# A graph network on one core: the first pass over source rows taken out, and every level's node rows stored and read back

### Which function is being tuned?

```python
x = layernorm(x + L0(x))      # attention over the edges into a node: softmax, then a sum
x = layernorm(x + L1(x))      # 3 sage layers: mean of x[src] over edges, two products, layernorm, relu, residual
x = layernorm(x + L2(x))      # 2 message rounds: segment_sum of messages, then a GRU cell
x = layernorm(x + L3(x))      # edge MLP, mean over edges, plus x @ Wn
# one sage layer
agg = segment_sum(x[edge_src], edge_dst) * inv_deg
h = relu(layer_norm(agg @ w_l[i] + b_l[i] + x @ w_r[i])); x = h + residual
# one message round
msg = concat([hv[src], hv[dst], he]) @ W_msg[t] + b_msg[t]
hv = gru_cell(segment_sum(msg, dst), hv, ...)
```

### What does the change do?

The stage "src" is gone. The node stream, now split into four chains ("first" beside d0, "third" beside d1 and d2, "gru" beside d3, "last" beside d4 and d5), handles all 98 tiles in each chain. After each level it turns its rows, copies them out and stores them in a table that has edge slots first and all nodes behind. Between chains the state goes to memory (levels 1, 3, 4, 5) and is loaded again. An edge whose source has no slot gathers from the node part, at row SLOTS + source. X, Y and rows_o have four node buffers where they had two, used by alternate batches. The scatter that builds the map from node to slot moved beside the first half of d0, its gather beside the second half.

```diff
-        ("src", TE, chain + saves),
...
-    STEP = {"src": (1, 2), "d0": (1, 2), "d1": (2, 1), "d2": (2, 1), "d3": (2, 1), "d4": (2, 1), "d5": (1, 1),
-            "d6": (1, 0)}
+    CHAINS = {
+        "first": ["turned_in", "x_in"] + norm(0) + save(1) + sage(0) + save(2) + sage(1) + save(3),
+        "third": sage(2) + norm(4) + save(4),
+        "gru": gru(0) + save(5),
+        "last": gru(1) + ["summed"] + norm(5) + save(6) + norm(6) + save(7),
+    }
+    CHAIN_OF = {"d0": "first", "d1": "third", "d2": "third", "d3": "gru", "d4": "last", "d5": "last"}
+    BATCHES = {"d0": (8, 9), "d1": (4, 4), "d2": (4, 5), "d3": (8, 9), "d4": (4, 4), "d5": (4, 5), "d6": (0, 0)}
+    LEAD = {"d0": 6, "d1": 4, "d2": 3, "d3": 4, "d4": 5, "d5": 4, "d6": 0}
...
-    ROUNDS = {"src": 10, "d0": 9, "d1": 3, "d2": 3, "d3": 4, "d4": 4, "d5": 5, "d6": 5, "nodes": 9}
+    ROUNDS = {"d0": 9, "d1": 3, "d2": 3, "d3": 4, "d4": 4, "d5": 5, "d6": 5,
+              "first": 4, "third": 3, "gru": 2, "last": 4}
...
-        table = {l: dram(f"table{l}", (2 * SLOTS, D)) for l in range(1, 7)}
+        table = {l: dram(f"table{l}", (SLOTS + TM * TILE, D)) for l in range(1, 7)}
+        node_state = {l: dram(f"node_state{l}", (TM * P, COLS)) for l in (1, 3, 4, 5)}
...
+            n_edge = (ROUNDS[ph] - 1) * len(pairs) + 1
+            per_batch = ROUNDS[CHAIN_OF[ph]] if batches else 0
+            n_node = (per_batch - 1) * batches + 1 if batches else 0
+            lead = LEAD[ph] / n_node if n_node and isinstance(t, int) and t == 0 else 0.0
+            order = sorted([(lead + (1 - lead) * (i + 0.5) / n_edge, 0, i) for i in range(n_edge)]
+                           + [((i + 0.6) / n_node, 1, i) for i in range(n_node)])
...
# TensorE
+            def third_chain(ph, t):
+                bs = node_bufs(t)
+                for b in bs:
+                    wait_loaded(pe, ph, t, b)
+                sage_layer(ph, t, bs, 2, [], False)
+                yield
+                norm_of(ph, t, bs, 4, [(wc["wfc"], Y), (centre[:, :], X)], ["added2"])
+                yield
+                turn_out(ph, t, bs, X, "any", 4, "normed4")
+                yield
+
+            def gru_chain(ph, t):
+                bs = node_bufs(t)
+                for b in bs:
+                    wait_loaded(pe, ph, t, b)
+                wait_last_batch(pe, ph, "rows_out5", t, bs[-1])
+                gates(ph, t, bs, 0, X, [], False)
+                yield
+                turn_out(ph, t, bs, Y, "any", 5, "hidden0")
+                yield
...
-            each_step(pe, "src", lambda t, bs: chain("src", t, bs, "any", True), nodes_of("src"))
...
# the slots' second part
-            v.tensor_scalar(idf2[:, :], g("slot1"), float(SLOTS), None, ALU.add).then_inc(ids_ready, 1)
+            v.tensor_scalar(idf2[:, :], g("src_of"), float(SLOTS + 1), None, ALU.add).then_inc(ids_ready, 1)
...
# SyncE
+            def load_nodes(ph, at):
+                chain = CHAIN_OF[EDGES[ph]]
+                for b in node_bufs(at):
+                    n = node_tile(ph, at, b % M)
+                    if chain == "first":
+                        from_, used = row_groups(a["x"], n)
+                        dma(rows[b][0:used, :], from_).then_inc(rows_loaded[b % M], 16)
+                    else:
+                        states = {"third": [(1, X), (3, Y)], "gru": [(4, X)], "last": [(4, X), (5, Y)]}[chain]
+                        for l, buf in states:
+                            dma(buf[b][:, :], node_state[l][bass.ds(n * P, P), :]).then_inc(loaded[b], 16)
...
+            def gru_chain(ph, at):
+                load_next_batch(ph, at)
+                yield
+                store_state(ph, at, 5, Y, "hidden0")
+                store_rows(ph, at, 5, 0)
+                yield
```

More of the change, by code:

```diff
@@ L39 @@
 OUTSIDE = 1 << 20
+ZEROS = 5
 def build(nc, a, out):
@@ L76, in build @@
     ]
-    STEP = {"src": (1, 2), "d0": (1, 2), "d1": (2, 1), "d2": (2, 1), "d3": (2, 1), "d4": (2, 1), "d5": (1, 1),
-            "d6": (1, 0)}
-    NODES = {ph: f"nodes_{ph}" for ph, (_, batches) in STEP.items() if batches}
-    node_batch, n = {}, 0
-    for ph, node_ph in NODES.items():
[L84 to L89, removed]
+    CHAINS = {
[7 more added lines that the diff above has]
+    LEAD = {"d0": 6, "d1": 4, "d2": 3, "d3": 4, "d4": 5, "d5": 4, "d6": 0}
+    OUTS = {"first": 3, "third": 1, "gru": 1, "last": 2}
+    STATES_IN = {"first": 0, "third": 2, "gru": 1, "last": 2}
+    STATES_OUT = {"first": 2, "third": 1, "gru": 1, "last": 0}
+    STEPS = (TE - 1) // B
+    assert TE == STEPS * B + 1 and STEPS >= 3
+    NODES = {ph: f"nodes_{ph}" for ph in CHAIN_OF}
+    EDGES = {node_ph: ph for ph, node_ph in NODES.items()}
+    first_batch, total_batches, n = {}, {}, {}
+    for ph, node_ph in NODES.items():
+        chain = CHAIN_OF[ph]
+        first_batch[node_ph] = n.get(chain, 0)
+        total_batches[node_ph] = BATCHES[ph][0] * (STEPS - 1) + BATCHES[ph][1]
+        n[chain] = first_batch[node_ph] + total_batches[node_ph]
+        PHASES.append((node_ph, M * total_batches[node_ph], CHAINS[chain]))
+    assert all(M * batches == TM for batches in n.values())
     is_nodes = lambda ph: ph.startswith("nodes_")
-    NODE_INC = 4
     tiles_of = {ph: tiles for ph, tiles, _ in PHASES}
@@ L176, in ring @@
             tiles = [sb(f"{name}{b}", [P, cols], dt) for b in range(edge + node)]
-            return tiles[:edge] * (B // edge) + tiles[edge:]
-        rows, rows_o, X, Y = (ring(n, B, M) for n in ("rows", "rows_o", "X", "Y"))
+            return tiles[:edge] * (B // edge) + tiles[edge:] * (2 * M // max(node, 1))
+        rows = ring("rows", B, M)
+        rows_o, X, Y = (ring(n, B, 2 * M) for n in ("rows_o", "X", "Y"))
         Z, R, W = (ring(n, M, M) for n in "ZRW")
@@ L277, in build, with pairs_of, next_pair, batches_of @@
         block = ctx.enter_context(nc.Block())
[L280 to L288, removed]
+        def pairs_of(t):
+            pairs = [(t, range(0, 2)), (t, range(2, B))]
+            if isinstance(t, int) and t == TE - 1 - B:
+                pairs.append((TE - 1, range(0, 1)))
+            return pairs
+        def next_pair(at, bs):
+            if bs == range(0, 2):
+                return at, range(2, B)
+            if isinstance(at, int) and at == TE - 1 - B:
+                return TE - 1, range(0, 1)
+            return None if bs == range(0, 1) else (at + B, range(0, 2))
+        def batches_of(ph, t):
+            return BATCHES[ph][isinstance(t, int) and t == TE - 1 - B]
+        def take_turns(ph, t, edge_rounds, node_rounds, fresh):
+            pairs, batches = pairs_of(t), batches_of(ph, t)
             fresh()
@@ L292, in take_turns @@
             node = (None for j in range(batches) for _ in node_rounds((t, j)))
[L294 to L298, removed]
+            n_edge = (ROUNDS[ph] - 1) * len(pairs) + 1
[4 more added lines that the diff above has]
+                           + [((i + 0.6) / n_node, 1, i) for i in range(n_node)])
             for _, nodes, i in order:
-                stream, count, rounds = (node, n_node, ROUNDS["nodes"]) if nodes else (edge, n_edge, ROUNDS[ph])
+                stream, count, rounds = (node, n_node, per_batch) if nodes else (edge, n_edge, ROUNDS[ph])
                 next(stream)
@@ L339, in wait, with wait_last_batch @@
                                                       + turn[ph, stage] * pair_size(t) + b % 2 + 1))
+        def wait_last_batch(eng, ph, stage, at, b):
+            k = kind(ph, stage)
+            first = isinstance(at[0], int) and at == (0, 0)
+            if not (first and base[ph, k] == 0):
+                v = base[ph, k] + (turn[ph, stage] - turns[ph, k]) * M + b % M + 1
+                eng.wait_ge(S[k], base[ph, k] if first else node_place(ph, at, M * turns[ph, k]) + v)
         def wait_before(eng, ph, stage, t, b, back=B):
@@ L686, in _, with first_chain @@
             act.wait_ge(prep_dve, 3)
[L688 to L694, removed]
+            def first_chain(ph, t):
+                bs = node_bufs(t)
+                for b in bs:
+                    wait_node_kept(act, ph, t, b)
+                    wait(act, ph, "turned_in", t, b)
+                    fn(X[b][:, :], PA[b][:, :], ACT.Copy).then_inc(sem_of(ph, "x_in"), 1)
@@ L702, in chain, with gru_chain, last_chain @@
                 yield
[L703 to L706, removed]
+                rows_out(ph, t, bs, 4, 0)
+                yield
+            def gru_chain(ph, t):
+                bs = node_bufs(t)
+                gates(ph, t, bs, 0, False)
+                yield
+                rows_out(ph, t, bs, 5, 0)
+                yield
+            def last_chain(ph, t):
+                bs = node_bufs(t)
+                gates(ph, t, bs, 1, False)
+                yield
@@ L1162, in is_last @@
-            def is_last(ph, at):
-                return isinstance(at[0], int) and first_node(ph, at) == (TM - M) * TILE
-            def load_nodes(first):
```

(44 more changed lines are left out.)

470 lines of the change are left out of this document (272 added, 198 removed).

### What does the profiler show before the change?

One profiled execution on the slowest core, in us unless ns is written; L12 is line 12 of the kernel. 1 busy time (PEld: TensorE's weight loads), 2 busy tenths in 40 slices (PEclk: granted clock), 3 DMA queues, 4 the chain that ended last, 5 costly groups with the idle time before them and its releaser, 6 DMA issues.

```text
span 5671.0 us, 55660 instructions
## 1 busy us (share of the span) xinstructions
PE 4345.6 (77%) x11277; PEld 1902.0 (34%) x11277; DVE 3604.2 (64%) x5457; ACT 2793.6 (49%) x4071; POOL 2530.1 (45%) x2763
## 2 busy tenths in 40 slices
PE   3998898987767677777878889877777878777554
PEld 1333343333323232323333333333333333333221
DVE  2656565666676767666868667566565666656553
ACT  1666666665555555554445555533344444442111
POOL 4542333207765555107737456333304232127776
PEclk8999999998988888888999999988888989898666
DMA  2111111111212121214425435233212232212220
GB/s 38 51 56 45 51 49 51 45 50 48 73 46 69 46 69 46 59 34 136 142 87 146 123 111 165 78 81 83 76 54 74 65 87 60 73 51 72 59 60 26
DMA packets 533070, 401.82 MB, mean 71 GB/s; under 512 B 359965, under 2 KB 362564, under 8 KB 532845
## 3 DMA queue, kind: packets, MB, share of 16 engines
q1 hardware_dynamic: 453620, 334.36, 19.3%
q0 software_dynamic: 76800, 64.99, 5.7%
q10 hardware_dynamic: 2444, 0.54, 0.0%
HBM read 229.96 MB, written 170.78 MB: 71 GB/s over the span
## 4 chain that ended last, share of the span: by engine, by line
PE 53%; DVE 20%; issue 12%; POOL 6%; ACT 6%; SPq 1%; DVEq 0%; DMA 0%; ACTq 0%; POOLq 0%
PE PA L441 23%; PE PB L432 14%; PE PB L441 7%; PE PA L465 4%; POOL out L1494 3%; POOL rows L1481 3%; DVE DN L966 2%; DVE AG L966 2%; PE PB L426 2%; DVE EF L966 2%; DVE R L905 2%; DVE Z L879 2%; ACT R L661 2%; DVE Z L886 1%; DVE X L879 1%
## 5 line engine op out<-in xcount | busy, mean ns | idle before, releaser
L432 PE MATMUL PB<-R,mean_block 128*128 128x512 f32 x2022 | 1064.3, 642 | 145.1 <-ACT R L659 127.0
L1429 POOL DMA_INDIRECT rows<-table,gi x1000 | 976.8, 977 | 382.6 <-issue 280.5
L659 ACT ACTIVATE R<-PA,bcent 128x512 f32<-128x512 f32 x1011 | 685.7, 687 | 923.9 <-PE PA L441 918.2
L879 DVE SCALAR_TENSOR_TENSOR X<-PA,bcent,R 128x512 f32<-128x512 f32 x567 | 418.8, 749 | 779.8 <-ACT R L661 764.7
L661 ACT ACTIVATE R<-PB,eps 128x512 f32<-128x512 f32 x1011 | 694.9, 687 | 393.7 <-PE PB L432 393.7
L441 PE MATMUL PA<-Y,wcentred 128*128 128x512 f32 x938 | 532.7, 668 | 259.6 <-DVE Y L897 183.0
L1429 POOL DMA_INDIRECT rows<-in_x,gi x600 | 611.7, 1020 | 213.5 <-issue 171.4
L432 PEld LDWEIGHTS PB<-R,mean_block 128*128 128x128 f32 x2022 | 340.6, 197 | 841.3 <-issue 613.7
L1381 POOL COPY gi<-src_slot 128x8 int32 (+1 forms) x125 | 31.1, 249 | 1196.1 <-PE PA L418 604.2
L879 DVE SCALAR_TENSOR_TENSOR Z<-PA,bcent,R 128x512 f32<-128x512 f32 x444 | 331.3, 746 | 299.2 <-ACT R L661 297.6
L905 DVE SCALAR_TENSOR_TENSOR R<-PA,bias,R 128x512 f32<-128x512 f32 x296 | 218.3, 749 | 435.7 <-PE PA L465 302.9
(11 more groups left out here) (206 smaller groups left out, 7291.9 us busy)
## 6 DMA issues: line engine op xcount, KB each, us to landing
table<-rows_o SPq DMA_DIRECT2D x150, 256.0 KB
table<-rows_o SPq DMA_DIRECT2D x300, 128.0 KB
X<-state SPq DMA_DIRECT2D x125, 256.0 KB
SAME<-same_d SPq DMA_DIRECT2D x125, 256.0 KB
DEG<-inv_degree_d SPq DMA_DIRECT2D x100, 256.0 KB
rows<-in_x SPq DMA_DIRECT2D x98, 256.0 KB, 3.1
out<-rows_o SPq DMA_DIRECT2D x98, 256.0 KB, 2.5
state<-X SPq DMA_DIRECT2D x75, 256.0 KB
```

The costliest lines, as they stand in the source:

```text
L432: mm(PB[b][:, :], mean_block[:, :], R[b][:, :], start=True, stop=True)\
L659: lambda b: fn(R[b][:, :], PA[b][:, :], ACT.Square, bias=bcent[:, c:c + 1]))
L879: v.scalar_tensor_tensor(dst[b][:, :], PA[b][:, :], bcent[:, c:c + 1], R[b][:, :], ALU.add, ALU.mult)\
L1429: g.indirect_dma_start(to[b][:, c * D:c * D + D], None, from_, column_of(gi[b], 8 * k + j))\
```

### How fast was the old version?

| | |
|---|---|
| median of 3 runs | 5674.42 us |
| the profiled execution's own time | 5672.83 us |
| its span | 5671.0 us |
| PE busy (matmul) | 4345.6 us, 77% |
| DVE busy | 3604.2 us, 64% |
| ACT busy | 2793.6 us, 49% |
| POOL busy | 2530.1 us, 45% |
| mean granted TensorE clock | 0.894 |
| bytes by DMA | 401.82 MB, mean 71 GB/s |
| chain that ended last, by engine | PE 53%, DVE 20%, issue 12%, POOL 6%, ACT 6% |

### What did the forecast say?

TensorE was taken to set the pace over most of the span, with holes waiting on ScalarE and VectorE steps. Sum: 5674 - 245 (net work) - 120 (holes) + 170 (bare node rounds) = 5480 us, range 5240 to 5750.

### Did it help?

The kernel now needs 0.91% more time.

The changed kernel takes 5722.16 us, the median of 4 runs (5718.94 to 5725.98), where the kernel before took 5670.88 us beside it: the ratio is 1.0091, 95% interval 1.0073 to 1.0108. It is slower by 0.9%, though a whole pass over 25 edge tiles is gone.

A forecast was written before the change was run, and what follows sets the result against it.

The forecast's parts named there:

- the first pass gives back TensorE's time: First pass: 25 edge tiles of 20 products and 28 transposes, about 25.4 us each; all 635 us of TensorE's work goes.
- 120 us of holes: First pass: about 120 us of its 1190 us are holes in which TensorE waits, and go with it.
- storing costs TensorE 370 us: Node tiles: storing all levels adds six sets of four transposes, 0.63 us a set, to each of 98 tiles, 370 us.
- ScalarE's copies cancel: ScalarE: its loss and gain of copies from dropping the first pass and storing the levels nearly cancel.
- the net on TensorE, -245 us: TensorE: first pass out and storing in give -265 us by rows, about -245 us as pipelined instructions overlap a little.
- bare node rounds cost 170 us: All stages but the last: some 170 node rounds directly follow a node round, about 1 us more hole each, +170 us.
- doubled traffic is free: DMA: traffic roughly doubles, from 71 to about 140 GB/s, priced at nothing.
- the way to the other side: Bare node rounds with 2 to 3 us holes, node states late, attention stage 73% busy: near 5760 us; slower 0.27.

### Why was the prediction wrong?

The prediction was 5480 us, faster; the change made the kernel slower, 5722 us against 5671.

**Main cause.** The first pass was worth less in time than the prediction gave it, and what it was worth went into storing the levels and into the new order of the work. Two measurements carry this. With the levels' storing almost removed, the changed kernel took 5554 us: storing costs 168 us, and without it the change as a whole was 119 us faster than the kernel before. The prediction had 540 us for that same part (710 for the pass, less 170 for the order). It was off by 242 us in all: 421 too much credit here, less some 175 that it charged too much for storing. With the first pass thinned to a quarter of its columns and everything else left as it was, the kernel before fell by 236 us (5674 to 5438), while TensorE's busy time fell by 349 and 109 us of new holes opened. What the whole pass was worth is an estimate from that run. It is 315 us if it goes by columns (three quarters taken away) and 430 us if it goes by TensorE's work (349 of 635 us taken away). It is at most some 585 us, if all that TensorE still spends on the thinned pass came back too: 194 us of products with 127 us of waits in front of them, and about 28 us of transposes. The new order and the states that pass through memory between stages then cost the rest, 315 - 119 to 585 - 119, some 200 to 470 us. That is what is left of a sum and was not measured by itself.

**Step: the first pass gives back TensorE's time.** This step failed. The prediction took the pass out at about 590 us of work (the 635, at the rate by which it took 265 us of net work as 245) and 120 us of holes, 710 us in all; the estimates from the thinned pass are 315 to 585. For each us of TensorE's work the prediction counted 0.93 us of time, with holes besides, and the thinned pass gave 0.68 without any. It had read in the rows that TensorE was busy 542 of 600 us there and took that as proof that TensorE's work set the pace. But with less work there holes opened where few had been: in the first pass TensorE waited 24 us for ScalarE's square in the norms, and 77 us in the thinned one. Most of those 77 us stand in front of the thinned edge products, so whether the pass had filled holes of the node stream or TensorE met its own latencies stays open. Both kernels walk 49 batches of two node tiles through the same chain. Averaged up to the start of the last stage, a batch takes (5050 - 70) / 49 = 101.6 us before and (5113 - 70) / 49 = 102.9 us after, with 70 us taken off for the start. That the average is alike does not show that the node stream sets the pace: with the pass thinned it fell to about 97 us.

**Step: storing costs TensorE 370 us.** Too dear. The rows' 0.63 us for four transposes was right to within 5%, but storing nearly as a whole, with its copies and bytes, cost 168 us. With three of four transposes left out, TensorE had 177 us less to do and the kernel fell by 42 us only. The transposes stand largely in time that TensorE would have waited anyway. The prediction made the same error with both signs, and the two partly cancel; most of it fell on the pass, because that term was the larger. It also let ScalarE's copies cancel. In busy time they nearly do (2794 to 2731 us), but some 100 of the 168 us are in neither the bytes alone nor three of four transposes alone, and the copies are the suspects, untested by themselves.

**Step: the net on TensorE, -245 us.** Measured -161 us. The mean granted clock fell from 0.894 to 0.871; between the levels 1.00 and 0.50 that is, as an estimate, 1200 us at half clock before and 1480 after. A transpose of a stored level went from 0.157 to 0.163 us on average, and products that follow a wait became dearer: the one behind the gates went from 0.549 to 0.686 us an instruction, while the one with mean_block hardly moved (0.526 to 0.533). Behind one hole of 10.8 us four instructions took 3.78 us at a granted clock of 0.50, where they take 1.98 at 1.00. The prediction priced the added holes as waiting alone.

**Step: bare node rounds cost 170 us.** Right in kind; in size too small, by the sum above, which leaves 200 to 470 us for the order and the states together. In d1 to d5 the time in which TensorE is not busy grew from 497 to 828 us, with 672 us more work there. The wait for the gates' last step in d4 and d5 went from 17 to 193 us, that for the edges' scans from 163 to 71. What the prediction missed is that an edge pair's scans, some 13 us in a row on VectorE, stand before the node stream's norm, with single waits of up to 10.9 us. With the scans put into two rounds the changed kernel took 5581 us, 141 us less, with the same instructions. The same edit on the kernel before made it 94 us slower, though its stage d5 gained 77 us. So the scans in one piece are no cost that both kernels bear alike over the whole span, and the order that suits one kernel does not suit the other. Moving edge rounds behind the gates without making new ones gave nothing (5733 us): the wait for the gates fell by 115 us, that for the scans rose by 120.

**Step: doubled traffic is free.** Nearly right: with 337 of the 741 MB left out the changed kernel fell by 23 us. The changed kernel ran at up to 202 GB/s over a stage.

**Step: the way to the other side.** It was named, with wide holes at bare node rounds, a late landing of states and a d0 at 73% busy, near 5760 us. The holes came, and d0, the attention stage, was 75% busy, near what was named. The late landings hardly came: TensorE waited 52 us for node states in all. The prediction gave slower only 0.27.

**Which engine bounds.** With steps of the node chain on VectorE shortened, the changed kernel fell by 78 us for 90 us of VectorE's busy time, 0.87 for one. On TensorE, with transposes cut, it was 0.24 for one. The Trainium skill, page "Perfetto Trace Analysis", section "Identifying the Most-Contended Engine", warns that the matmul busy share is not a good measure of how near TensorE is to its roofline, and names the busy share of its weight loads as one of the measures to take in its place; the engine with the highest occupancy is to be optimized first. These runs agree: TensorE's 73% would put it first, its weight loads' 35% (PEld on the page of the profile) stand below VectorE's 57%, and VectorE gave more for each us. VectorE's gain came largely through TensorE, though: 63 of the 77 us by which the span fell are busy time of TensorE on the same instructions.

What stays open: how much of the 421 us missing lies in the pass and how much in the order; how the order's 200 to 470 us divide between bare rounds, the extra joints of the chains, the wait for stored rows and the lower clock, which no run changed by itself; and why the split scans made d3 38 us longer, where TensorE's wait for stored states grew from 19 to 37 us and that for the gates from 76 to 87 us.

### What carries over to other kernels?

Price removed work by what its engine would do in its place. If another stream runs batch after batch through a long chain of dependent steps, work between its steps can be partly filler; here removed work was worth 0.24 to 0.68 us of time for each us of TensorE. When work moves between stages of two interleaved streams, count the rounds of each stream in every stage; where one outnumbers the other, its latency can stand bare, and a new split of rounds is worth trying before the change is judged (here 141 us, from 0.9% slower to 1.6% faster than the kernel before). Look on each engine for the longest run of steps of one stream: it can be the other's wait. And price a new hole with what stands behind it: look at the granted clock of the products that follow.

### What did the runs show of the hardware?

- 1470 transfers that carried 256 KB where they could carry 32 KB, 337 MB more in all, beside 1200 small gathers of the tables' rows, cost 23 us of 5.7 ms; the DMA share was up to 0.64 in a stage, at 202 GB/s.
- A VectorE step with 64 instead of 512 columns took 328 ns instead of 551 ns: an eighth of the columns, 60% of the time.
- After TensorE had stood still for 10.83 us, its next products ran at a granted clock of 0.50, four instructions in 3.78 us; before the hole it was 1.00, and four took 1.98 us.
- The granted clock did not rise or fall with TensorE's work alone: with 177 us less to do its mean went from 0.871 to 0.865, and with the same instructions it went to 0.881 where the scans were split and to 0.880 where steps of the chain on VectorE were shortened. In the kernel before it was 0.96 in the stretch where TensorE was busy 83% of the time, and 0.73 in d6 at 56%.
